# Binary convolution with residual: the rows below of blocks 4 to 15 copied by GpSimd instead of VectorE

## The edit

For pieces 3 to 8 the copy below is made by GpSimd, between its copies of rows and above of the same piece, and VectorE makes none of them. It signals its own semaphore, and TensorE waits for whichever engine copied a piece.

```diff
 DVE_ROWS = 3
 POOL_ROWS = 16
+POOL_BELOW = 9
...
+        def below_is_copied(i):
+
+            if i < DVE_ROWS:
+                return below_copied, i
+            if i < POOL_BELOW:
+                return pool_below, i + 1 - DVE_ROWS
+            return below_copied, i + DVE_ROWS - POOL_BELOW
...
-                elif i:
+                elif i and not DVE_ROWS <= i < POOL_BELOW:
                     dve.wait_ge(*rows_are_copied(i - 1))
                     dve.wait_ge(*rows_are_copied(i))
...
                 pool.wait_ge(signed, i + 1)
                 if DVE_ROWS <= i < POOL_ROWS:
                     nc.gpsimd.tensor_copy(*rows(i)).then_inc(pool_rows, 1)
+                if DVE_ROWS <= i < POOL_BELOW:
+                    pool.wait_ge(*rows_are_copied(i - 1))
+                    pool.wait_ge(*rows_are_copied(i))
+                    if i == DVE_ROWS:
+
+                        pool.wait_ge(*below_is_copied(i - 1))
+                    nc.gpsimd.tensor_copy(*below(i)).then_inc(pool_below, 1)
                 nc.gpsimd.tensor_copy(*above(i)).then_inc(pool_above, 1)
...
-                            pe.wait_ge(below_copied, piece)
+                            pe.wait_ge(*below_is_copied(piece))
...
-                        pe.wait_ge(below_copied, piece + 1)
+                        pe.wait_ge(*below_is_copied(piece + 1))
```

More of the change, by code:

```diff
@@ L104, in build @@
         pool_above = sem("pool_above")
-        below_copied = sem("below_copied")
+        below_copied, pool_below = sem("below_copied"), sem("pool_below")
         convolved, added, stored = sem("convolved"), sem("added"), sem("stored")
```

## The program it belongs to

```python
def ste_sign(t): return t + stop_gradient(jnp.sign(t) - t)   # forward: sign(t)

# x (8, 32, 384, 384) f32, W (32, 32, 3, 3) f32
# _gn: group norm, 16 groups of 2 channels, over (2, 384, 384), no scale or shift
conv = conv_general_dilated(ste_sign(_gn(x)), ste_sign(W), (1, 1), padding=[(1, 1), (1, 1)])
return x + conv
```

## Baseline

| what | value |
|---|---|
| time, median of 2 | 127.85 us (127.4 to 128.31) |
| the profiled execution | 128.18 us, its span 126.1 us on core 6, the slowest |
| spans of the 8 cores | 123.3 to 126.1 us |
| PE, DVE, ACT, POOL busy | 61.6, 72.0, 61.8, 20.7 us |
| add, L211, DVE x53 | 44.0 us, mean 864 ns |
| copy below, L201, DVE x27 | 9.7 us, mean 358 ns |
| copy above, L255, POOL x29 | 13.5 us, mean 466 ns |
| copy of rows, L254, POOL x13 | 5.8 us, mean 446 ns |
| wait for the last stores | 6.9 us |

### Its profile

The page is one execution under the profiler, slowest core; times in us unless marked ns, Lnnn a source line. Parts: engine busy times, 40 slices in busy tenths (PEclk is TensorE's granted clock), DMA queues, the critical chain, the costliest instruction groups (busy, mean ns, idle before and its releaser), DMA issues.

```text
span 126.1 us, 1633 instructions; the slowest of 8 cores (123.3 to 126.1 us)
## 1 busy us (share of the span) xinstructions
PE 61.6 (49%) x622; PEld 38.0 (30%) x622; DVE 72.0 (57%) x97; ACT 61.8 (49%) x67; POOL 20.7 (16%) x51
## 2 busy tenths in 40 slices
PE   0001000000110000149998999999999999995000
PEld 0001000000110000134545656565666666663000
DVE  0005000008920009995629999999999999998000
ACT  4004000008900009975389999999999994000000
POOL 3000000000000000000027777742133131000000
PEclk9999999999999999999999999999999999999955
DMA  3998999998998969999303799999999998999991
GB/s 85 309 375 249 296 343 359 359 374 281 327 359 312 405 218 333 318 349 303 116 3 110 274 358 377 342 329 362 345 351 344 351 355 340 362 351 339 337 344 45
DMA packets 6343, 38.11 MB, mean 302 GB/s; under 512 B 704, under 2 KB 1600, under 8 KB 5440
## 3 DMA queue, kind: packets, MB, share of 16 engines
q1 hardware_dynamic: 6336, 38.01, 88.4%
HBM read 19.14 MB, written 18.87 MB: 301 GB/s over the span
## 4 chain that ended last, share of the span: by engine, by line
DVE 42%; DMA 36%; PE 6%; issue 3%; ACT 2%; SPq 1%; DVEq 0%; POOL 0%
DMA matrix_and_image<-x_pieces 36%; DVE matrix_and_image L211 30%; DVE sums L178 7%; DVE win_b L201 6%; PE psum L265 5%; ACT win_b L237 2%; PE psum L273 1%; SPq L164 1%; DVEq L70 0%; POOL win_a L254 0%; ACT scaled_totals L227 0%; PE psum L277 0%; DVEq L197 0%
## 5 line engine op out<-in xcount | busy, mean ns | idle before, releaser
L303 PE MATMUL psum<-win_a,sign_weights 128*64 128x384 fp8e4 x288 | 49.0, 328 | 0.7 <-DVE win_b L201 0.3
L303 PE MATMUL psum<-win_b,sign_weights 128*64 128x384 fp8e4 x288 | 49.0, 328 | 0.0
L178 DVE TENSOR_REDUCE sums<-matrix_and_image 128x1 f32<-128x3072 f32 (+3 forms) x11 | 20.4, 1895 | 41.5 <-DMA matrix_and_image<-x_pieces 41.5
L211 DVE TENSOR_TENSOR matrix_and_image<-psum,matrix_and_image 128x768 f32<-128x768 f32 (+1 forms) x53 | 44.0, 864 | 0.0
L237 ACT ACTIVATE win_b<-matrix_and_image,minus_mean 128x1536 fp8e4<-128x1536 f32 (+2 forms) x29 | 37.4, 1348 | 0.0
L222 ACT ACTIVATE psum<-matrix_and_image 128x3072 f32<-128x3072 f32 (+3 forms) x11 | 17.3, 1571 | 41.2 <-DMA matrix_and_image<-x_pieces 40.7
L303 PEld LDWEIGHTS psum<-win_a,sign_weights 128*64 128x64 bf16 x288 | 29.4, 109 | 19.4 <-DVE win_b L201 6.3
L273 PE MATMUL psum<-sums,matrix_and_image 128*128 128x2 f32 x18 | 4.6, 326 | 53.0 <-DVE sums L178 53.0
L303 PEld LDWEIGHTS psum<-win_b,sign_weights 128*64 128x64 bf16 x288 | 29.4, 109 | 0.0
L255 POOL COPY win_a<-win_b 32x384 int32<-32x384 int32 (+3 forms) x29 | 13.5, 466 | 80.7 <-ACT win_b L237 79.9
L273 PEld LDWEIGHTS psum<-sums,matrix_and_image 128*128 128x128 f32 x18 | 4.9, 311 | 54.5 <-DVE sums L178 42.3
(11 more groups left out here) (13 smaller groups left out, 2.9 us busy)
## 6 DMA issues: line engine op xcount, KB each, us to landing
matrix_and_image<-x_pieces SPq DMA_DIRECT2D x2, 6144.0 KB, 36.8
out_rows<-matrix_and_image SPq DMA_DIRECT2D x18, 384.0 KB, 3.8
out_rows<-matrix_and_image SPq DMA_DIRECT2D x8, 768.0 KB, 6.3
out_rows<-matrix_and_image SPq DMA_DIRECT2D x3, 1536.0 KB, 8.6
matrix_and_image<-x_pieces SPq DMA_DIRECT2D x3, 768.0 KB, 52.8
matrix_and_image<-x_pieces SPq DMA_DIRECT2D x1, 1600.0 KB, 8.9
matrix_and_image<-x_pieces SPq DMA_DIRECT2D x1, 1536.0 KB, 50.1
out_rows<-matrix_and_image SPq DMA_DIRECT2D x4, 192.0 KB, 4.3
```

What stands on the lines that cost most here:

```text
L178: nc.vector.tensor_reduce(total, part, AX.X, ALU.add).then_inc(dve_summed, 1)
L211: nc.vector.tensor_tensor(in_blocks[:, first:end], psum[:, bank:bank + end - first, 0:W], in_blocks[:, first:end], ALU.add).then_inc(added, 1)
L303: done = nc.tensor.matmul(psum[tile * TILE:(tile + 1) * TILE, k % BANKS, 0:W], sign_weights[:, at:at + TILE], window[:, start:start + W], ...
```

## Expected

The prediction took the output stage to be bound by its stores, so that only the early adds move the end. It summed 127.85 - 0.2 + 0.9 to about 128.5 us, with a range of 127.1 to 130.1.

## Timing with the edit

The kernel now needs 1.1% more time.

| what | before | after |
|---|---|---|
| time, median | 127.94 us (35 runs) | 129.08 us (36 runs) |
| ratio to before, 95% interval | | 1.0106 [1.0085, 1.0127] |
| last add ends, counted from the start of the first add | 49.9 us | 51.9 us |
| copy below of piece 9 starts, counted the same way | 7.33 us | 8.55 us |
| first add to the end of the span, mean of the 8 cores | 59.3 us | 61.3 us |

A forecast was written before the change was run, and what follows sets the result against it.

The forecast's parts named there:

- GpSimd would be the slowest engine for blocks 4 to 15: GpSimd's two-block pieces grow from 0.80 to about 1.22 us, against VectorE's about 0.5 us a block.
- VectorE's copy below for block 16: It waits for GpSimd's rows, moving from 73.76 to about 74.7 us with the adds; nearly all 0.9 us reaches the end.
- 0.2 us off the time: In the final sum, 0.2 us is subtracted from 127.85 us, with no reason stated.
- the end follows the early adds: Output stage: bound by stores, with some 0.5 us idle between 71 and 76 us; only early adds move the end.
- the adds of blocks 3 to 7 would come 0.5 us earlier: Early output stage: these adds come perhaps 0.5 us earlier, but the lead is gone by block 12.
- The way that was named to a clearly slower end: GpSimd's copies stretch to 0.50 us, TensorE waits; block 16 another 2.2 us later, 130.7 us; slower by over 2%: 0.11.

## Afterwards

### Why the prediction was right in direction and less than half the size

**The main cause.** The kernel became 1.1% slower (ratio 1.0106 [1.0085, 1.0127]) because GpSimd, with a third copy in each piece of two blocks, became the slowest engine of the stage's first 8 us: 1.27 us a piece instead of 0.84 us, where before VectorE added two blocks in 1.0 to 1.15 us. TensorE and VectorE then waited for GpSimd. With the extra copies on GpSimd alone, into a tile that nobody reads, and VectorE's work left as it was, the kernel took 1.0134 [1.0075, 1.0192] of the time before. With the copies taken off VectorE and given to nobody it took 1.0000 [0.9953, 1.0046]. The load is the loss, and the relief is worth nothing measurable. The stores, which before had kept the DMA engines 91% busy and more in that stretch, moved 2.92 MB instead of 3.65 MB from 5.2 to 15.2 us after the first add.

**That GpSimd would be the slowest engine for blocks 4 to 15: right.** The prediction gave 1.22 us a piece; it is 1.27 us. The difference is the new copy's wait for the rows that GpSimd has just copied: 0.12 to 0.14 us lie between the end of the one and the start of the other (from 65.87 to 65.99 us in piece 3), against 0.05 to 0.06 us between copies that do not depend on each other. The Trainium skill, page "GPSIMD Engine Reference", section "Instruction dispatch", says that consecutive GpSimd instructions are no barrier between its cores, and that a wait on the producer's semaphore belongs between two of them when the second reads partitions that another core wrote. What a wait on GpSimd's own semaphore costs in this kernel is the 0.07 us or so just read.

**That VectorE's copy below for block 16, in program order ahead of the adds of blocks 12 to 15, would carry the lateness on: right, but sized at 0.9 us, and this is the term that missed.** The copy started 1.22 us late (8.55 against 7.33 us after the first add), and the adds behind it 1.55 us late (9.15 against 7.60 us). GpSimd's 0.05 us more in each of six pieces is 0.3 us of the difference, and the copy's own stretch from 0.34 to 0.68 us is another 0.3 us. The prediction also took 0.2 us off the time without saying for what, and no run shows a gain in time.

**What was left out altogether: a GpSimd that is late is also busy, and a busy GpSimd slows VectorE's copies.** Before, GpSimd paused for ScalarE in every piece of four blocks, and VectorE's copy below mostly took 0.34 us. After, it worked off its lateness without a pause, and the copies of pieces 9 to 12 took 0.61 to 0.68 us. At the last add the lateness came to 2.0 us. With GpSimd's copies above of these pieces cut to one word, the last add was 1.2 us late. With the kernel before left alone but for one more GpSimd copy in each of pieces 9 to 12, VectorE's copies took 0.50 to 0.88 us. The Trainium skill, page "SBUF — State Buffer", section "Who interferes with whom", gives a mechanism: VectorE in a two-port mode, which a copy can enter, and GpSimd share one port pair, and whoever issues first holds it for the whole instruction. The trace mostly agrees. In the changed kernel VectorE's copy of piece 9 began 0.04 us behind a GpSimd copy and ended 0.21 us after that one's end, having taken 0.68 us. In the kernel before, one that began 0.09 us ahead of a GpSimd copy kept its 0.34 us, and the GpSimd copy took 0.63 us instead of 0.51 us. The order of the starts does not decide alone: in the kernel with the extra copies beside pieces 9 to 12, a copy of VectorE that began 0.28 us into a GpSimd copy took 0.88 us and ended only after the next GpSimd copy had ended too, though it had begun 0.17 us ahead of that one; one that began 0.24 us ahead of the next GpSimd copy went in between, and that copy took 0.66 us.

**That the end follows the early adds, because the stores bound the stage: supported for lateness, not shown for a lead.** The last add is 2.0 us late, and the time grew by 1.4 us. With GpSimd kept busy beside pieces 9 to 12 only, the last add was 0.9 us late and the ratio 1.0010 [0.9973, 1.0048]. With three pieces instead of six moved, the last add was 0.3 us late, the adds of blocks 6 to 15 were 0.7 to 0.8 us late, and the ratio was 1.0077 [1.0029, 1.0126]. So the time goes with the adds of the first 16 blocks rather than with the last one; that the stores have nothing in reserve there is the likely reason. A lead was not seen to reach the end: with the copies taken off VectorE and given to nobody, the adds of blocks 8 to 15 came about 0.5 us early, and the ratio was 1.0000 [0.9953, 1.0046], which leaves room for 0.6 us at most. The intervals of the two runs with late adds overlap, so how the 1.4 us divide between the adds up to block 16 and the slowed copies behind them stays open.

**That the adds of blocks 3 to 7 would come 0.5 us earlier: half right.** They came 0.1 to 0.5 us earlier, since TensorE held them up, and by block 8 they were 0.4 us late (5.73 against 5.32 us after the first add), four blocks sooner than forecast.

**The way that was named to a clearly slower end, GpSimd's copies stretched to 0.50 us, did not come.** In pieces 3 to 8 they stayed at 0.34 to 0.35 us. Its price was mis-summed as well: 0.50 less 0.34 us is 0.16 us a copy and not 0.12 us, so 18 copies would have made 2.9 us and not 2.2 us.

Together the forecast of 128.5 us, 0.65 us over the 127.85 us it started from, is less than half of the 1.4 us measured: its mechanism held, and it was short by the wait within GpSimd's pieces and by the slowed copies of VectorE.

### What to carry to other kernels

Before work moves to an engine that looks idle, compare its time for one piece with the pace at which the piece is consumed in that stretch: GpSimd was 16% busy over the span and still the slowest engine for 8 us. Where the stores bound a stage, look at the first adds before the last one: here a loss among them was only partly caught up, and a lead bought nothing measurable. And a GpSimd that loses its pauses also slows VectorE's copies, so count these in the stretch in which it catches up.

### What the runs showed of the hardware

VectorE's copy of 32x384 int32 within SBUF took 0.34 us when GpSimd was idle or began a copy just behind it, and more when it began early in one. The later the GpSimd copy ended, the longer it took: on every core of all kernels run, such a copy that was stretched ended 0.20 to 0.25 us after the GpSimd copy in which it began, but for the one of 0.88 us in the kernel with the extra copies, which ended that long after the next. One that began over 0.4 us into a GpSimd copy of 0.5 us lost nothing. GpSimd pays where VectorE begins first, as in these rows of core 0 of the kernel before:

```profile
75.15 0.34 DVE L201 COPY win_b<-win_a 32x384 int32<-32x384 int32 x1
```

```profile
75.24 0.63 POOL L255 COPY win_a<-win_b 32x384 int32<-32x384 int32 x1
```

In the changed kernel GpSimd's copies of four-block pieces hardly suffered: they took 0.50 to 0.52 us up to 80 us. VectorE's adds, with one input in PSUM, kept their 0.93 to 0.96 us a pair of blocks in both kernels.
